# A graph layer on one core: 1/std of groups 3 and 4 in a chain of its own, and the first block's products four groups behind z

**Profile.** The page is one execution under the profiler, slowest core; times in us unless marked ns, Lnnn a source line. Parts: engine busy times, 40 slices in busy tenths (PEclk is TensorE's granted clock), DMA queues, the critical chain, the costliest instruction groups (busy, mean ns, idle before and its releaser), DMA issues.

```text
span 280.6 us, 3915 instructions
## 1 busy us (share of the span) xinstructions
PE 270.6 (96%) x1468; PEld 161.7 (58%) x1468; DVE 236.0 (84%) x413; ACT 172.6 (62%) x137; POOL 42.6 (15%) x97
## 2 busy tenths in 40 slices
PE   7999997699999999999999999999999999999994
PEld 7867665366876874444444444444444444478883
DVE  3897965889498999799869799997979999798986
ACT  2537484976488766656658655665865667585140
POOL 2572593300000031010010000002000000200000
PEclk9999999989999999999999999999999999999999
DMA  7995795892424699999999999999999999994122
GB/s 271 423 374 207 249 401 213 251 354 109 152 92 207 225 354 330 402 423 412 368 397 353 420 425 388 409 392 397 376 418 425 381 403 385 417 350 181 40 106 81
DMA packets 16171, 88.11 MB, mean 314 GB/s; under 512 B 2264, under 2 KB 2776, under 8 KB 7960
## 3 DMA queue, kind: packets, MB, share of 16 engines
q1 hardware_dynamic: 12528, 76.55, 69.9%
q0 software_dynamic: 3344, 11.29, 11.3%
q10 hardware_dynamic: 280, 0.02, 0.1%
HBM read 83.63 MB, written 4.23 MB: 313 GB/s over the span
## 4 chain that ended last, share of the span: by engine, by line
PE 83%; DVE 5%; DMA 4%; POOL 4%; issue 2%; ACTq 0%; SPq 0%; DVEq 0%; POOLq 0%
PE bank L1010 58%; PE bank L989 8%; PE bank L966 7%; PE bank L951 6%; DMA h_t<-rstd_dram 2%; DMA mask<-w_near 2%; PE bank L908 1%; POOL late_guess L398 1%; DMA rstd_dram<-rstd_rows 1%; DVE moments L620 1%; POOL late_b L407 1%; POOL late_var L388 1%; DVE w_all L803 1%; DVE w_all L800 1%; PE bank L1041 1%
## 5 line engine op out<-in xcount | busy, mean ns | idle before, releaser
L1010 PE MATMUL bank<-mask,ops 128*128 128x512 f16 (+1 forms) x896 | 171.1, 352 | 0.0
L545 ACT ACTIVATE mask<-raw,steep_bias 128x2048 f16<-128x2048 int32 x64 | 125.4, 2000 | 46.6 <-PE bank L1010 42.2
L1010 PEld LDWEIGHTS bank<-mask,ops 128*128 128x128 f16 x896 | 87.4, 98 | 82.2 <-issue 0.6
L718 DVE TENSOR_TENSOR mask<-mask 128x1024 f16<-128x1024 f16 x32 | 21.9, 685 | 7.8 <-ACT mask L545 7.8
L989 PE MATMUL bank<-mask,ops 128*128 128x256 f16 x224 | 25.6, 273 | 1.9 <-DVE mask L721 1.9
L989 PEld LDWEIGHTS bank<-mask,ops 128*128 128x128 f16 x224 | 21.7, 98 | 7.4 <-issue 2.9
L723 DVE TENSOR_TENSOR mask<-mask 128x1024 f16<-128x1024 f16 x32 | 22.1, 692 | 1.1
L966 PE MATMUL bank<-xs,w_all 128*128 128x512 f32 x40 | 19.9, 644 | 2.6 <-DVE xs L677 2.6
L721 DVE TENSOR_TENSOR mask<-mask 128x1024 f16<-128x1024 f16 x32 | 21.9, 686 | 0.0
L719 DVE TENSOR_TENSOR mask<-mask 128x1024 f16<-128x1024 f16 x32 | 21.9, 685 | 0.0
L734 DVE TENSOR_TENSOR counts<-counts,counts_pair 128x1024 f16<-128x1024 f16 x27 | 18.7, 692 | 0.9
(11 more groups left out here) (141 smaller groups left out, 222.3 us busy)
## 6 DMA issues: line engine op xcount, KB each, us to landing
raw<-adj_t SPq DMA_DIRECT2D x64, 1024.0 KB, 7.9
parts<-x_t POOLq DMA_DIRECT2D x3, 1024.0 KB, 9.4
raw<-x_nat SPq DMA_DIRECT2D x5, 512.0 KB, 9.6
xs<-x_turned SPq DMA_DIRECT2D x5, 512.0 KB, 10.3
out<-parts POOLq DMA_DIRECT2D x8, 256.0 KB, 6.9
xs<-x_nat SPq DMA_DIRECT2D x3, 512.0 KB, 6.5
h_t<-rd_dram POOLq DMA_DIRECT2D x3, 512.0 KB, 8.3
mean_wide<-mean_dram POOLq DMA_DIRECT2D x5, 256.0 KB, 4.2
```

The costliest lines, as they stand in the source:

```text
L545: nc.scalar.activation(mask[:, u % RING, A11:A22 + 1, s * COLS:(s + 1) * COLS], raw[:, step % RAWS, :].rearrange("p (q n) -> p q n", q=4), ...
L718: nc.vector.tensor_tensor(m[:, S1], m[:, A21], m[:, A22], ALU.add).then_inc(s1_ready, 1)
L1010: last = nc.tensor.matmul(product_out(b, p), ops[:, o, t, part, :], mask[:, u % RING, slot, left:left + WIDTHS[b]], start=(t == 0 and part ...
```

**Starting point.**

| what | value |
|---|---|
| median of 3 runs | 282.88 us (282.4 to 284.05) |
| profiled execution, its own time | 282.37 us |
| its span in the profile | 280.6 us |
| mean granted TensorE clock | 0.994 |
| TensorE busy | 270.6 us, 96% |
| VectorE busy | 236.0 us, 84% |
| ScalarE busy | 172.6 us, 62% |
| GpSimd busy | 42.6 us, 15% |

**Task.**

```
h    = max(layernorm(x), 0)                  # x: 4096 x 256, fp32
mask = (adj > 0)                             # adj: 4096 x 4096, int32, entries 0 or 1
agg  = mask @ h / max(rowsum(mask), 1)
self = h @ W_self + b_self
nb   = agg @ W_nb + b_nb
out  = x + relu(concat(self, nb) @ W_comb + b_comb)
```

**Patch.** The chain that makes 1/std of groups 3 to 7 on GpSimd is split in two, for groups 3 and 4 and for groups 5 to 7, and the first now stands ahead of the broadcasts of the means of groups 3 and 4. 1/std of groups 3 and 4 is copied beside the means of groups 5 to 7 and turned, stored and loaded with them; that of groups 5 to 7 travels in a third batch, turned by VectorE in step 3 and stored by ScalarE at the end of step 4. On TensorE the first block's products of a group stand four groups behind z (`LAG`), not three. The mask sums of unit 0 go from VectorE's step 2 to step 3, those of unit 1 from step 4 to step 5 (`SUMS`), and the mean of group 4 is added ahead of step 2.

```diff
-LAG = 3
+LAG = 4
 LATE = 3
 LATER = 5
+LATE_CHAINS = ((3, 5), (5, 8))
-SUMS = {2: 0, 4: 1, 6: 2, 7: 3}
+SUMS = {3: 0, 5: 1, 6: 2, 7: 3}
...
-            def late_normaliser():
-                pool.wait_ge(moments_ready, GROUPS)
-                late = slice(LATE, GROUPS)
+            def late_normaliser(j):
+                first_g, end_g = LATE_CHAINS[j]
+                n = end_g - first_g
+                pool.wait_ge(moments_ready, end_g)
+                late = slice(first_g - LATE, end_g - LATE)
...
-            pool.wait_ge(mean_stored[0], 64)
+            late_normaliser(0)
+            pool.wait_ge(rows_stored[0], 64)
             spread_mean(3)
             spread_mean(4)
-            late_normaliser()
-            pool.wait_ge(mean_stored[1], 64)
+            pool.wait_ge(rows_stored[1], 64)
             spread_mean(5)
-            pool.wait_ge(rstd_stored, 64)
             pool.wait_ge(s_in_psum, 4)
             spread_rstd(0, 3, 2)
+            late_normaliser(1)
             spread_mean(6)
+            pool.wait_ge(rows_stored[2], 64)
             pool.wait_ge(s_in_psum, 6)
             spread_rstd(1, 5, 2)
...
             def take_z(g):
                 if g >= LATE:
-                    act.wait_ge(late_rstd_ready, 2)
+                    act.wait_ge(late_rstd_ready, 2 if g < LATER else 4)
...
                 if g < LATE:
                     take_s(g, 0)
                     take_s(g, 1)
-                    store_rstd()
                 if g + 2 < GROUPS:
                     make_h(g + 2)
+                if g == LATER - 1:
+                    store_rows(2, 12)
...
+                nc.vector.tensor_tensor(mean, moments[:, g, :, 1], moments[:, g, :, 4], ALU.add).then_inc(late_summed, 1)
+                if i == 1:
+                    dve.wait_ge(late_rstd_ready, 2)
+                    nc.vector.tensor_copy(columns[:, 1, 3:5, :], rstd[:, LATE:LATER, :]).then_inc(columns_ready, 1)
...
             def turn_rstd():
-                dve.wait_ge(late_rstd_ready, 2)
-                nc.vector.transpose(rstd_rows[:, :], rstd[:, :, :].rearrange("p g q -> p (g q)")).then_inc(rstd_turned, 1)
+                dve.wait_ge(late_rstd_ready, 4)
+                nc.vector.tensor_copy(columns[:, 2, 0:3, :], rstd[:, LATER:GROUPS, :]).then_inc(columns_ready, 1)
+                turn(2, 4)
...
             take_mean(3)
+            take_mean(4)
             for g in range(2, GROUPS):
                 b_side(g)
-                if g + 2 < GROUPS:
+                if LATER <= g + 2 < GROUPS:
                     take_mean(g + 2)
                 take_low(g - 1)
-                if g == 2:
-                    turn_rstd()
                 if g in SUMS:
                     a_side(SUMS[g])
+                if g == LATE:
+                    turn_rstd()
                 if g >= LATE:
                     take_s(g)
```

More of the change, by code:

```diff
@@ L63, in gnn_kernel @@
     KC = D // P
-    mean_dram = nc.dram_tensor("mean_dram", (GROUPS * 4, P), F32, kind="Internal").ap()
-    rstd_dram = nc.dram_tensor("rstd_dram", (GROUPS * 4, P), F32, kind="Internal").ap()
+    rows_dram = nc.dram_tensor("rows_dram", (3, 32, P), F32, kind="Internal").ap()
     rd_dram = nc.dram_tensor("rd_dram", (BLOCKS, 2 * COLS), F32, kind="Internal").ap()
@@ L102, in gnn_kernel @@
         shift = sb("shift", [P, GROUPS, 4], F32)
[L103 to L110, removed]
+        late_a = sb("late_a", [P, GROUPS - LATE, 4], F32)
+        late_b = sb("late_b", [P, GROUPS - LATE, 4], F32)
+        late_var = sb("late_var", [P, GROUPS - LATE, 4], F32)
+        late_guess = sb("late_guess", [P, GROUPS - LATE, 4], F32)
+        columns = sb("columns", [P, 3, 8, 4], F32)
+        rows = sb("rows", [P, 3, 32], F32)
         mean_wide = sb("mean_wide", [P, 2, COLS], F32)
@@ L144, in gnn_kernel, with mean_place, rstd_place @@
                                                        for g in range(LATE, GROUPS)]
+        def mean_place(g):
+            return (0, g - LATE) if g < LATER else (1, g - LATER)
+        def rstd_place(g):
+            return (1, 3 + g - LATE) if g < LATER else (2, g - LATER)
         rstd_wide = h_t[:, :, :, :].rearrange("p r c n -> p (r c) n")
@@ L199, in gnn_kernel @@
         late_cleared = sem("late_cleared")
[L200 to L203, removed]
+        columns_ready = sem("columns_ready")
+        rows_ready = sem("rows_ready")
+        rows_stored = [sem(f"rows_stored{i}") for i in range(3)]
         mean_landed = [sem(f"mean_landed{g}") for g in range(GROUPS)]
@@ L211, in gnn_kernel @@
         late_rstd_ready = sem("late_rstd_ready")
-        rstd_stored = sem("rstd_stored")
         rstd_landed = [sem(f"rstd_landed{i}") for i in range(3)]
@@ L379, in normaliser @@
                 nc.gpsimd.tensor_tensor(shift[:, g, :], mean_neg[:], rstd[:, g, :], ALU.mult).then_inc(shift_ready, 1)
-            def late_normaliser():
-                pool.wait_ge(moments_ready, GROUPS)
-                late = slice(LATE, GROUPS)
-                m = moments[:, late]
+            def late_normaliser(j):
[3 more added lines that the diff above has]
+                late = slice(first_g - LATE, end_g - LATE)
+                m = moments[:, first_g:end_g]
                 nc.gpsimd.tensor_tensor(late_a[:, late], m[:, :, :, 1], m[:, :, :, 4], ALU.subtract)
                 nc.gpsimd.tensor_tensor(late_b[:, late], m[:, :, :, 2], m[:, :, :, 5], ALU.add).then_inc(late_sums_ready, 1)
-                pool.wait_ge(late_sums_ready, 1)
+                pool.wait_ge(late_sums_ready, 2 * j + 1)
                 nc.gpsimd.tensor_scalar(late_var[:, late], late_b[:, late], 1.0 / D, EPS, ALU.mult, ALU.add)
@@ L390, in late_normaliser @@
                                         ALU.mult).then_inc(late_sums_ready, 1)
-                pool.wait_ge(late_sums_ready, 2)
+                pool.wait_ge(late_sums_ready, 2 * j + 2)
                 nc.gpsimd.tensor_tensor(late_a[:, late], late_guess[:, late], late_guess[:, late],
                                         ALU.mult).then_inc(late_between_ready, 1)
-                pool.wait_ge(late_between_ready, 1)
+                pool.wait_ge(late_between_ready, j + 1)
                 nc.gpsimd.tensor_tensor(late_var[:, late], late_a[:, late], late_var[:, late],
@@ L396, in late_normaliser @@
                                         ALU.add).then_inc(late_var_ready, 1)
-                pool.wait_ge(late_var_ready, 1)
-                nc.gpsimd.tensor_tensor(late_guess[:, late], late_var[:, late], half_neg[:, :].rearrange("p (g q) -> p g q", g=1)
-                                        .broadcast_to([P, GROUPS - LATE, 4]),
+                pool.wait_ge(late_var_ready, j + 1)
+                nc.gpsimd.tensor_tensor(late_guess[:, late], late_var[:, late],
+                                        half_neg[:, :].rearrange("p (g q) -> p g q", g=1).broadcast_to([P, n, 4]),
@@ L400, in late_normaliser @@
                                         ALU.pow).then_inc(late_guess_ready, 1)
-                pool.wait_ge(late_guess_ready, 1)
+                pool.wait_ge(late_guess_ready, j + 1)
                 for i in range(2):
-                    target = (late_guess, rstd)[i]
+                    target = late_guess[:, late] if i == 0 else rstd[:, first_g:end_g]
                     nc.gpsimd.tensor_tensor(late_a[:, late], late_var[:, late], late_guess[:, late],
                                             ALU.mult).then_inc(late_newton_ready, 1)
-                    pool.wait_ge(late_newton_ready, 3 * i + 1)
+                    pool.wait_ge(late_newton_ready, 6 * j + 3 * i + 1)
@@ L407, in late_normaliser @@
                     nc.gpsimd.tensor_tensor(late_b[:, late], late_a[:, late], late_guess[:, late],
                                             ALU.mult).then_inc(late_newton_ready, 1)
-                    pool.wait_ge(late_newton_ready, 3 * i + 2)
+                    pool.wait_ge(late_newton_ready, 6 * j + 3 * i + 2)
                     nc.gpsimd.tensor_scalar(late_a[:, late], late_b[:, late], -0.5, 1.5,
                                             ALU.mult, ALU.add).then_inc(late_newton_ready, 1)
-                    pool.wait_ge(late_newton_ready, 3 * i + 3)
@@ L413, in late_normaliser @@
-                    nc.gpsimd.tensor_tensor(target[:, late], late_a[:, late], late_guess[:, late],
+                    pool.wait_ge(late_newton_ready, 6 * j + 3 * i + 3)
+                    nc.gpsimd.tensor_tensor(target, late_a[:, late], late_guess[:, late],
                                             ALU.mult).then_inc(late_rstd_ready, 1)
-                    pool.wait_ge(late_rstd_ready, i + 1)
+                    pool.wait_ge(late_rstd_ready, 2 * j + i + 1)
             def spread_mean(g):
@@ L419, in spread_mean @@
                     pool.wait_ge(mean_added, g - LATER + 1)
+                i, slot = mean_place(g)
                 pool.dma_start(mean_wide[:, (g - LATE) % 2, :],
```

(34 more changed lines are left out.)

**Estimate beforehand.** The prediction took TensorE to bound the kernel. It summed -0.7 us for the earlier start, +3.1 for displaced products, 0 for the clock and +0.5 for mask sums to +2.9 us: 285.8 us, range 282.6 to 288.0.

**Outcome.** Change in run time: +1.1%.

| | before | after |
|---|---|---|
| median | 283.31 us (282.4 to 284.5) | 286.17 us (284.8 to 288.04) |
| ratio to before | | 1.011, 95% interval 1.0084 to 1.0136 |
| profiled execution, its own time | 282.37 us | 286.04 us |
| its span | 280.6 us | 284.2 us |
| TensorE busy | 270.6 us | 271.7 us |

What follows compares the result with a forecast made beforehand.

Steps and rivals of the forecast that it cites:

- losing time only before and in product S of group 4: TensorE, stretch the change touches: that product starts at 54.32 us and its eight matmuls lose 2.0 us to the clock.
- With 1/std early, the relu of group 4 and the drain of z of group 3 end at 44.3 us in place of 48.7.: ScalarE, idle 4.50 us before that relu: relu (1.15 us) and drain (1.91 us) end at about 44.3 us, not 48.7.
- VectorE needs 4.8 us from there.: VectorE, after the drain of z of group 3: differences of B, mean of group 5 and low halves take 4.8 us.
- Mask sums of 3.3 us and the turn of 0.4 us ahead of the drain.: VectorE, before the drain of S of group 3: unit 0's sums add 3.3 us, second 1/std batch's turn about 0.4.
- Product S of group 4 starts 0.7 us earlier, near 53.6 us.: TensorE: 44.3 + 4.8 + 3.3 + 0.4 gives 52.8 us; the product starts near 53.6 us, 0.7 us earlier.
- +3.1 us for the displaced products.: TensorE: first group of block products now stands behind product S of group 4, leaving the wait unfilled; +3.1 us.
- The clock is lost as before.: TensorE, product S of group 4: the 2.0 us clock loss is expected again, so the change adds 0.
- +0.5 us at the drain of S of group 5.: VectorE: mask sums stand ahead of the drain of S of group 5 as well; +0.5 us.

**Why the prediction came out right, and which step missed.**

The main cause: the change moved the first block's products one group further behind z, and TensorE's wait ahead of product S of group 4 was left empty. In the trace 28 matmuls, 3.06 us, went from ahead of product z of group 4, where TensorE has to wait in any case, to the end of the stage, where nothing hides them. The distance alone, put into the kernel before, made it slower by 1.33% (286.6 us). Taken back from the changed kernel, with the mask sums in their old places, it turned 284.3 into 280.2 us on one chip; on another the same kernel took 281.8 us. The two other parts of the change work against each other: the separate chain for 1/std of groups 3 and 4, without the two moves, makes the kernel before faster (ratios 0.9908 and 0.993), and the new places of the mask sums take 1.4 to 1.9 us of this away. The changed kernel with the distance at three and the sums in their new places was not tried. Before, TensorE waited 1.88 us for these very sums ahead of the first group's products:

```profile
45.51 2.79 PE L989 MATMUL bank<-mask,ops 128*128 128x256 f16 x24 [1.88 <-DVE mask L721]
```

So the two moves belong together: some of the first group's products need the mask sums of unit 0, which VectorE makes in the new place from 50.0 us on. The prediction read TensorE as losing time only before and in product S of group 4; this wait it left out. Its forecast does not change by it, since it counts from the start of that product.

Point by point:

- **With 1/std early, the relu of group 4 and the drain of z of group 3 end at 44.3 us in place of 48.7.** Measured 44.3 us. Right.
- **VectorE needs 4.8 us from there.** This step missed. It took 5.7 us (44.3 to 50.0), since VectorE stood idle 0.90 us for the mean of group 5, whose broadcast, issued at 39.95 us, was 6.8 us on its way. Before, VectorE did not wait for that mean. The prediction took the 4.8 us over from a place where that mean was not late. Nor was VectorE's work the last thing there: in the chain of waits before, the drain of S of group 3 is released by the broadcast of 1/std,

```profile
48.54 5.01 DMA h_t<-rstd_dram
```

  which landed at 53.55 us, some 0.1 us after VectorE's low halves. Two limits stood at one place, and the prediction counted one. In the kernel after, this broadcast landed at 50.4 us and was none.
- **Mask sums of 3.3 us and the turn of 0.4 us ahead of the drain.** Measured 3.3 us (50.01 to 53.29) and 0.35 us. In duration right. But putting both units' sums back in their old places gave only 1.9 us (1.4 by the ratios) and not 3.3, because GpSimd's second chain (1/std of groups 5 to 7), whose result the turn waits for, then ended at 51.5 us and was the next limit. Putting back those of unit 0 alone gave about the same (284.5 against 284.3 us).
- **Product S of group 4 starts 0.7 us earlier, near 53.6 us.** It started at 54.36 us, 0.04 us later than before. The miss is VectorE's idle 0.90 us, less 0.1 us in the other terms.
- **+3.1 us for the displaced products.** Measured 3.06 us. Right.
- **The clock is lost as before.** The eight matmuls of product S of group 4 took 5.56 us against 5.40, where 3.43 is the full-clock figure. Right, within 0.2 us.
- **+0.5 us at the drain of S of group 5.** TensorE waits 0.41 us for that drain, before product S of group 6. Right in size.

The sum said 285.8 us and the median is 286.17 us, inside the range. With the start of product S of group 4 as measured, 0.04 us later in place of 0.7 earlier, the same sum gives +3.6 us, which is what the two spans show (3.6 us); the medians, 2.9 us apart, come nearer to the forecast than that sum does. That the forecast of +2.9 us meets their difference to a tenth is luck: one term of the sum was off by 0.7 us.

In these two traces TensorE's wait of 7.09 us in one piece cost about as much clock as waits of 1.9 and 2.6 us had before. The granted clock in steps of 1 and 2 us (window, its length, busy us and instructions of PE, PEld, DVE, ACT, POOL, then granted clock, DMA share, GB/s), before:

```profile
55.00:56.00 1.00, 1.00 (x3) 0.35 (x2) 0.00 (x0) 1.00 (x4) 0.54 (x1) 0.65 0.91 254
...
57.00:58.00 1.00, 1.00 (x3) 0.48 (x2) 1.00 (x3) 1.00 (x1) 0.00 (x0) 0.50 1.04 418
58.00:59.00 1.00, 1.00 (x3) 0.37 (x2) 0.97 (x3) 1.00 (x2) 0.00 (x0) 0.64 1.03 414
```

and after:

```profile
52.00:54.00 2.00, 0.00 (x0) 0.00 (x0) 1.90 (x5) 2.00 (x4) 0.00 (x0) 0.50 0.85 262
...
57.00:58.00 1.00, 1.00 (x3) 0.40 (x2) 0.97 (x1) 0.00 (x0) 0.00 (x0) 0.50 1.00 156
58.00:59.00 1.00, 1.00 (x4) 0.52 (x3) 1.00 (x2) 0.71 (x1) 0.00 (x0) 0.93 1.02 418
```

After, the clock was at 0.50 (1.2 of 2.4 GHz) already during the wait, where it costs nothing, and by the share of the last row it went back at about 58.1 us. Before, it fell only at about 55.3 us, with TensorE at work again, and came back at about 58.7 us. Both paid some 2 us (5.40 and 5.56 us for what takes 3.43). The loss is not always that: with the mask sums of unit 0 alone put back, the same eight matmuls took 6.00 us after a wait of 6.04 us. The Trainium skill, "TensorE: Matmul & The Clock Gate", "HAM oscillation — how this bites in real kernels", tells of this: after a wait the next products start at the low clock. The kernel after agrees; in the kernel before the fall came one microsecond into the work.

**What to carry to other kernels.**

Independent work that stands in a wait is worth its whole duration (here 3.06 us). Before such work is moved behind the wait, see in the trace that the wait is gone, and not only that its first part has become shorter: here z came 4.5 us earlier and S did not. And when a stage passes its data round four engines and through DRAM, removing one limit gives at most the distance to the next; read from the chain what comes second (here GpSimd's second chain, done at 50.7 us, where VectorE without the mask sums would have been free at 50.0) before a gain is put into a sum.

**What the runs showed of the hardware that was not expected.**

- **The low clock is a cost that moves.** With the separate chain of 1/std alone, a wait of 2.08 us before product S of group 4 was followed by the low clock (5.40 us for eight matmuls that take 3.4 at the full one). There it cost nothing that shows, since TensorE still had to wait 0.64 us before product S of group 5. With VectorE's turn of the second 1/std batch put behind its drain of S of group 3, the wait before product S of group 4 was 1.66 us and the product took 3.70 us, but after 3.50 us of wait before product S of group 5 the low clock was found there (5.12 us), and the kernel was slower (283.3 against 280.2 and 281.8 us) though its first wait was shorter.
- **GpSimd's small operations grow beside VectorE's.** On 128 x 12 elements the same multiply of the second chain took 1.87 us while VectorE made the low halves of group 2 and 0.21 us a little later, in the changed kernel with the mask sums in their old places:

```profile
47.62 2.03 DVE L721 TENSOR_TENSOR ops<-parts,ops 128x1792 f16<-128x1792 f32 x1
47.85 1.87 POOL L411 TENSOR_TENSOR late_b<-late_a,late_guess 128x12 f32<-128x12 f32 x1
...
50.68 0.21 POOL L411 TENSOR_TENSOR late_b<-late_a,late_guess 128x12 f32<-128x12 f32 x1
```

  The Trainium skill, "GPSIMD Engine Reference", "8. Key points", says that GpSimd shares its SBUF interfaces with VectorE, with contention when VectorE's instruction has two SBUF inputs; the low halves have two, and the trace agrees. The size of the growth shows a pattern: the slow multiply ends at 49.72 us, 0.07 us after VectorE's instruction (49.65 us), and in each of the six profiled executions with a second chain one such operation ends 0.06 to 0.08 us after the low halves. The mask sums, moved beside the start of the chain, stretched its first five operations from 0.2 to between 0.5 and 0.7 us as well. After them the chain was 2.0 us behind the kernel after, and at its end 0.8 us, since its later operations were stretched less there (by 2.1 us in sum, against 3.3).
- **A broadcast's way varies with what else is loading.** In the kernel after, 1/std of groups 3 and 4, issued at 40.5 us among the loads of the mask, landed 9.9 us later; that of groups 5 and 6, of the same size and issued at 63.3 us, took 4.1 us. The core's DMA share was 0.86 from 43 to 54 us and 0.26 from 60 to 66 us. The Trainium skill, "DMA: Bandwidth & Descriptors", "Issuing engines are not separate DMA queues", says that transfers issued by different engines run on the same 16 DMA engines and interleave; the two durations agree with it, though no run here changed the load alone.
